# A two-layer graph network: the gate's bias goes from a TensorE product to a VectorE addition in PSUM

**Profile.** The page is one execution under the profiler, slowest core; times in us unless marked ns, Lnnn a source line. Parts: engine busy times, 40 slices in busy tenths (PEclk is TensorE's granted clock), DMA queues, the critical chain, the costliest instruction groups (busy, mean ns, idle before and its releaser), DMA issues.

```text
span 145.4 us, 3735 instructions
## 1 busy us (share of the span) xinstructions
PE 134.4 (92%) x1045; PEld 120.6 (83%) x1045; DVE 122.2 (84%) x527; ACT 104.8 (72%) x286; POOL 113.0 (78%) x212
## 2 busy tenths in 40 slices
PE   7699969999999999999999999999999998999830
PEld 2379958989898989989898989898989896989620
DVE  0999988979998989899989999998789697898760
ACT  0556764475695987699789689885698958799910
POOL 8688799995969796999999896989698936763330
PEclk9999999999999999999999999999999999999997
DMA  3798270204220527040555500422002050023143
GB/s 88 214 297 216 77 198 21 72 2 144 77 74 0 144 78 215 0 128 24 144 146 149 147 0 0 137 82 77 0 5 71 3 147 5 0 72 108 51 119 94
DMA packets 26136, 13.17 MB, mean 91 GB/s; under 512 B 889, under 2 KB 26114, under 8 KB 26114
## 3 DMA queue, kind: packets, MB, share of 16 engines
q1 hardware_dynamic: 25830, 12.78, 30.7%
q10 hardware_dynamic: 284, 0.13, 0.3%
HBM read 8.72 MB, written 4.19 MB: 89 GB/s over the span
## 4 chain that ended last, share of the span: by engine, by line
PE 79%; POOL 5%; DVE 5%; issue 3%; DMA 2%; ACT 1%; POOLq 0%; DVEq 0%
PE b_agg L1191 9%; PE b_e L1222 9%; PE b_hg L1209 9%; PE b_turn L1113 9%; PE b_v L1200 9%; PE b_pv L1231 8%; PE b_hg L1168 8%; PE b_hg L1181 8%; PE b_v L1113 5%; DMA pool_of_tiles<-in_x 2%; PE b_hg L1178 2%; POOL pool_of_tiles L400 2%; POOL pool_of_tiles L416 1%; DVE bn L745 1%; PE b_hg L1154 1%
## 5 line engine op out<-in xcount | busy, mean ns | idle before, releaser
L745 DVE BATCH_NORM_STATS2 bn<-pool_of_tiles 128x6 f32<-128x128 f32 x128 | 27.6, 277 | 3.0 <-DMA pool_of_tiles<-in_x 2.6
L409 POOL TENSOR_SCALAR pool_of_tiles<-pool_of_tiles,neg_means,roots 128x128 f32<-128x128 f32 x60 | 28.1, 480 | 1.3
L400 POOL TENSOR_SCALAR pool_of_tiles<-pool_of_tiles,neg_means,roots 128x128 f32<-128x128 f32 x60 | 27.0, 463 | 0.5
L416 POOL TENSOR_TENSOR pool_of_tiles<-att,pool_of_tiles 128x512 f32<-128x512 f32 x15 | 19.0, 1273 | 6.6 <-ACT att L509 6.6
L379 POOL TENSOR_TENSOR roots<-variances,minus_half 128x8 f32<-128x8 f32 x13 | 21.3, 1641 | 0.0
L545 ACT ACTIVATE p<-logits,neg_max 128x128 f32<-128x128 f32 x64 | 20.5, 399 | 0.6 <-DVE neg_max L843 0.6
L1191 PEld LDWEIGHTS b_agg<-vals,onehot 128*128 128x128 f32 x128 | 15.9, 191 | 4.0 <-issue 3.8
L1231 PE MATMUL b_pv<-hW,pT 128*128 128x129 f32 x128 | 17.1, 276 | 1.0 <-ACT att L509 0.7
L509 ACT ACTIVATE att<-b_pv,rinv 128x128 f32<-128x128 f32 x60 | 17.1, 373 | 1.0 <-DVE rinv L865 1.0
L1191 PE MATMUL b_agg<-vals,onehot 128*128 128x128 f32 x128 | 17.1, 277 | 0.6 <-issue 0.6
L1209 PE MATMUL b_hg<-w_hw,pool_of_tiles 128*128 128x130 f32 x128 | 17.2, 276 | 0.0
(11 more groups left out here) (148 smaller groups left out, 273.8 us busy)
## 6 DMA issues: line engine op xcount, KB each, us to landing
adj<-in_adj SPq DMA_DIRECT2D x16, 256.0 KB, 2.9
pool_of_tiles<-in_x SPq DMA_DIRECT2D x15, 256.0 KB, 2.8
out<-pool_of_tiles SPq DMA_DIRECT2D x15, 256.0 KB, 2.3
out<-pool_of_tiles SPq DMA_DIRECT2D x2, 128.0 KB, 2.8
pool_of_tiles<-in_x ACTq DMA_DIRECT2D x1, 128.0 KB, 2.9
pool_of_tiles<-in_x SPq DMA_DIRECT2D x1, 128.0 KB, 2.6
W_loop<-in_L_gnn_W_loop SPq DMA_DIRECT2D x1, 64.0 KB, 2.1
Wg_loop<-in_L_gnn_Wg_loop SPq DMA_DIRECT2D x1, 64.0 KB, 2.0
```

What stands on the lines that cost most here:

```text
L400: ins = pool.tensor_scalar(graph(xn0[r], b), graph(x[g % X_RING], b), neg_means[m][:, 0, b:b + 1], rstd[0][m][:, b:b + 1], ALU.add, ALU.mult)
L409: ins = pool.tensor_scalar(graph(xn1[r], b), graph(x1[g % Y_RING], b), neg_means[r][:, 1, b:b + 1], rstd[1][r][:, b:b + 1], ALU.add, ALU.mult)
L745: ins = nc.vector.bn_stats(bn[k][r][:, b, :], graph(tile, b))
```

**Timings so far.**

- time, median of 3: 145.92 us (145.86 to 146.8)
- the profiled execution: 147.22 us, span 145.4 us
- TensorE products busy: 134.4 us (92%)
- VectorE busy: 122.2 us (84%)
- GpSimd busy: 113.0 us (78%)
- ScalarE busy: 104.8 us (72%)
- chain that ended last: TensorE 79%, GpSimd 5%, VectorE 5%
- granted TensorE clock, mean: 0.995 of full speed

**Task.**

```python
h = relu(layernorm(x))
# layer 0: relation 1 alone; b, bg are one row each
hW = h @ W_loop.T
vals = (hW + b) * sigmoid(hW @ Wg_loop.T + bg)
x = x + relu((adj.T == 1) @ vals)          # per graph
# layer 1: attention over the graph
h = relu(layernorm(x))
h = h @ W_w.T + W_b
q, k = h @ Q_w.T + Q_b, h @ K_w.T + K_b
e = leaky_relu(q @ k.T / sqrt(128), 0.2)
a = softmax(where(adj == 0, -1e9, e))
x = x + relu(a @ h)
```

**Patch.** The bias product is taken out of the gate's products. VectorE adds the bias row to `g` in PSUM before the tanh, in all groups (for the first group to `h` and `g` together, in two halves). The three bias rows are loaded to all 128 partitions, and the three biases of the second layer also as columns; the products that made rows and columns, and the split in bf16, go. ScalarE halves the one row. ScalarE's queue issues the loads of the rows and of two weights, and the store of the last half. The order of steps in the lists of all engines is another (shown for VectorE in two groups).

```diff
 def gate_arguments(pe, S, g, vals=0, hwS=0, h_biased=0, tanh=0):
...
-    nc.tensor.matmul(g_view[:, :, :], spread[:, :], parts[:, D:2 * D].unsqueeze(1).to_broadcast([128, PER, D]),
-                     start=True, stop=False)
     for b in range(PER):
-        ins = nc.tensor.matmul(g_view[:, b, :], graph(h0T[g % 2], b), w_hg[:, D:2 * D], start=False, stop=b == PER - 1)
+        ins = nc.tensor.matmul(g_view[:, b, :], graph(h0T[g % 2], b), w_hg[:, D:2 * D], start=True, stop=True)
     ins.then_inc(S["hg"], 1)

+def bias_first_gates(dve, S, half):
+    first = half == 0
+    two = slice(graphs_of(half)[0], graphs_of(half)[-1] + 1)
+    dve.wait_ge(S["hg_first" if first else "hg"], 1)
+    dve.wait_ge(rows_moved, 1)
+    nc.vector.tensor_tensor(hg_view[:, two, :], hg_view[:, two, :], each_graph(gate_rows, 2), ALU.add)\
+        .then_inc(S["biased_first" if first else "biased"], 1)
+
+def bias_gates(dve, S, g):
+    dve.wait_ge(S["hg"], g + 1)
+    nc.vector.tensor_tensor(g_view[:, :, :], g_view[:, :, :], each_graph(gate_rows[:, D:2 * D]), ALU.add)\
+        .then_inc(S["biased"], 1)

 def gate_tanh(act, S, g, half=None):
-    act.wait_ge(S["hg_first" if first else "hg"], g + 1)
+    act.wait_ge(S["biased_first" if first else "biased"], g + 1)

+def load_rows(engine):
+    for k, name in enumerate(("L0_gnn_b_loop", "L0_gnn_bg_loop", "L1_gnn_W_b")):
+        row = t[name] if k < 2 else t[name].unsqueeze(0)
+        engine.dma_start(rows[:, k * D:(k + 1) * D], row.to_broadcast([128, D])).then_inc(rows_in, 16)
+def load_columns(engine):
+    engine.dma_start(W_wb[:, D:D + 1], t["L1_gnn_W_b"].unsqueeze(1)).then_inc(column_in, 16)
...
 def turn_score_weights(pe):
...
-    for k in range(3):
-        ins = nc.tensor.matmul(b_pv[:, 3 * D + k:3 * D + k + 1], bias_row[:, k * D:(k + 1) * D], ones[:, 0:1],
-                               start=True, stop=True)
 def query_key_products(pe):
...
-    nc.tensor.matmul(b_pv[:, 4 * D:5 * D], ones[:, :], rows[0:1, 0:D], start=True, stop=True)
...
-def fold_gate_rows(dve):
-def fold_gate_rest(dve):
+def fold_rows(act):
+    act.wait_ge(rows_in, 48)
+    nc.scalar.activation(rows[:, 0:D], rows[:, 0:D], ACT.Copy, scale=0.5).then_inc(rows_moved, 1)
...
 def vector_program(dve, S):
...
+    bias_gates(dve, S, 11)
     bias_h(dve, S, 11)
-    second_statistics(dve, S, 10)
+    steep_branch(dve, S, 8)
     gated_values(dve, S, 11)
-    take_mask(dve, S, 8)
+    invert_sums(dve, S, 7)
+    scores_to_logits(dve, S, 8)
+    hw_to_sbuf(dve, S, 9)
     first_statistics(dve, S, 14)
...
 @block.scalar
     scalar_program(act, main)
+    store_last(act, main, 1)
```

More of the change, by code:

```diff
@@ L34 @@
 HW_COLS = D + 2
-CONSTANTS = 9
+CONSTANTS = 7
 NAMES = (
@@ L142, in build @@
         W_wb = sb("W_wb", [128, D + 3])
[L143 to L149, removed]
+        WgT = sb("WgT", [128, 128])
+        QKT = sb("QKT", [128, 2 * D])
+        AC = sb("AC", [128, 2, D + 1])
+        A, C = AC[:, 0, 0:D], AC[:, 1, 0:D]
+        a_col, c_col = AC[:, 0, D:D + 1], AC[:, 1, D:D + 1]
         w_hg = sb("w_hg", [128, 2 * D])
@@ L153, in build @@
         v_bias = sb("v_bias", [128, 1])
[L154 to L157, removed]
+        rows = sb("rows", [128, 2 * D + HW_COLS])
+        gate_rows = rows[:, 0:2 * D]
+        hw_row = rows[:, 2 * D:2 * D + HW_COLS]
         over = sb("over", [128, GROUPS])
@@ L205, in graph, with each_graph @@
             return tile[:, b * D:(b + 1) * D]
-        def twice(row):
-            return row.unsqueeze(1).to_broadcast([128, 2, row.shape[1]])
+        def each_graph(row, count=PER):
+            return row.unsqueeze(1).to_broadcast([128, count, row.shape[1]])
         def by_graph(tile):
@@ L221, in build @@
         products_in = sem("products_in")
-        scores_in = sem("scores_in")
+        column_in = sem("column_in")
+        score_columns_in = sem("score_columns_in")
+        rows_moved = sem("rows_moved")
         turned = sem("turned")
@@ L311, in sync_program @@
             load_adj(sp, S, 8)
-            load_adj(sp, S, 9)
             store(sp, S, 1)
             load_x(sp, S, 12)
+            load_adj(sp, S, 9)
+            store(sp, S, 2)
             load_x(sp, S, 13)
-            store(sp, S, 2)
             load_adj(sp, S, 10)
+            load_x(sp, S, 14)
             store(sp, S, 3)
-            load_x(sp, S, 14)
             load_adj(sp, S, 11)
+            load_x(sp, S, 15)
+            store(sp, S, 4)
             load_adj(sp, S, 12)
-            store(sp, S, 4)
-            load_x(sp, S, 15)
             store(sp, S, 5)
@@ L594, in scalar_program @@
             fold_queries_keys(act)
-            one_hot(act, S, 1)
+            relu_first(act, S, 2)
+            gate_tanh(act, S, 1)
+            fold_scores(act)
             one_hot(act, S, 2)
[L597 to L600, removed]
+            relu_second(act, S, 0)
+            gate_tanh(act, S, 2)
+            mask(act, S, 1)
+            v_to_sbuf(act, S, 0)
+            relu_first(act, S, 3)
             one_hot(act, S, 3)
[L602 to L605, removed]
             one_hot(act, S, 4)
-            v_to_sbuf(act, S, 0)
             gate_tanh(act, S, 3)
+            relu_second(act, S, 1)
             relu_first(act, S, 4)
-            relu_second(act, S, 1)
+            exponentials(act, S, 0)
+            v_to_sbuf(act, S, 1)
+            one_hot(act, S, 5)
+            pT_to_sbuf(act, S, 0)
             gate_tanh(act, S, 4)
[L612 to L615, removed]
             relu_second(act, S, 2)
             relu_first(act, S, 5)
+            mask(act, S, 2)
             mask(act, S, 3)
+            v_to_sbuf(act, S, 2)
             exponentials(act, S, 1)
+            attention(act, S, 0)
+            pT_to_sbuf(act, S, 1)
+            relu_first(act, S, 6)
             relu_second(act, S, 3)
-            v_to_sbuf(act, S, 2)
-            attention(act, S, 0)
             gate_tanh(act, S, 5)
-            pT_to_sbuf(act, S, 1)
-            one_hot(act, S, 5)
             one_hot(act, S, 6)
-            relu_first(act, S, 6)
-            one_hot(act, S, 7)
+            exponentials(act, S, 2)
             v_to_sbuf(act, S, 3)
-            relu_second(act, S, 4)
-            exponentials(act, S, 2)
-            gate_tanh(act, S, 6)
             attention(act, S, 1)
@@ L635, in scalar_program @@
             relu_first(act, S, 7)
+            relu_second(act, S, 4)
             mask(act, S, 4)
+            gate_tanh(act, S, 6)
+            exponentials(act, S, 3)
+            v_to_sbuf(act, S, 4)
+            attention(act, S, 2)
+            pT_to_sbuf(act, S, 3)
             mask(act, S, 5)
-            v_to_sbuf(act, S, 4)
-            exponentials(act, S, 3)
+            one_hot(act, S, 7)
             relu_second(act, S, 5)
             gate_tanh(act, S, 7)
-            attention(act, S, 2)
@@ L699, in scalar_program @@
+            relu_second(act, S, 11)
+            gate_tanh(act, S, 13)
+            one_hot(act, S, 13)
             v_to_sbuf(act, S, 11)
+            exponentials(act, S, 10)
+            attention(act, S, 9)
             one_hot(act, S, 14)
-            exponentials(act, S, 10)
-            one_hot(act, S, 15)
-            relu_first(act, S, 15)
-            relu_second(act, S, 12)
-            attention(act, S, 9)
-            gate_tanh(act, S, 14)
-            pT_to_sbuf(act, S, 10)
+            pT_to_sbuf(act, S, 10)
@@ L708, in scalar_program @@
+            mask(act, S, 13)
+            gate_tanh(act, S, 14)
+            relu_second(act, S, 12)
+            relu_first(act, S, 15)
+            exponentials(act, S, 11)
+            one_hot(act, S, 15)
             v_to_sbuf(act, S, 12)
-            mask(act, S, 12)
-            mask(act, S, 13)
+            attention(act, S, 10)
+            gate_tanh(act, S, 15)
+            pT_to_sbuf(act, S, 11)
             mask(act, S, 14)
+            relu_second(act, S, 13)
             mask(act, S, 15)
-            relu_second(act, S, 13)
@@ L820, in hw_to_sbuf @@
             nc.vector.tensor_tensor(hW[g % 2][:, two, :], hg_view[:, two, 0:HW_COLS],
-                                    hw_row[:, :].unsqueeze(1).to_broadcast([128, len(graphs_of(half)), HW_COLS]), ALU.add)\
+                                    each_graph(hw_row, len(graphs_of(half))), ALU.add)\
                 .then_inc(S["hwS"], 1)
@@ L955, in vector_program @@
             second_statistics(dve, S, 2)
-            first_statistics(dve, S, 6)
-            bias_h(dve, S, 3)
-            gated_values(dve, S, 3)
-            take_mask(dve, S, 0)
-            steep_branch(dve, S, 0)
-            scores_to_logits(dve, S, 0)
+            bias_gates(dve, S, 3)
+            take_mask(dve, S, 0)
+            bias_h(dve, S, 3)
+            steep_branch(dve, S, 0)
+            gated_values(dve, S, 3)
+            scores_to_logits(dve, S, 0)
+            hw_to_sbuf(dve, S, 1)
@@ L971, in vector_program @@
             hw_to_sbuf(dve, S, 2)
             residual(dve, S, 4)
```

(219 more changed lines are left out.)

309 lines of the change are left out of this document (135 added, 174 removed), and 1 row of the table NAMES.

**After the run.** Change in run time: +3.2%.

The changed kernel takes 151.0 us (median of 4 runs, 150.43 to 151.67) against 146.36 us of the kernel before, measured beside it: 1.0318 times as long, with a 95% interval of 1.0254 to 1.0382. The profiled execution took 150.43 us, with a span of 148.6 us; the span before was 145.4 us. The mean granted TensorE clock was 0.994 of full speed in it and 0.972 to 0.973 in the other three runs, which took 150.93 to 151.67 us, so the trace shows the shortest of the four.

The account below looks back on a forecast made before the run. TensorE bounds the middle before the change, VectorE after it. 145.9 + 1 (middle) - 1.2 (start) - 0.3 (store) = 145.4 us, or 145.0 us with VectorE's backlog partly absorbed at the end; range 142.2 to 147.6 us.

Parts of the forecast that it names:

- The start: Before the middle: split (0.42 us), six tiny products (0.75 us), row product (0.4 us) go, half addition (about 0.4 us) comes; gain 1.2 us.
- The middle: From 30 to 120 us: the bound passes from TensorE to VectorE, with some 2 us of gaps: 91 us, loss about 1 us.
- forecast 689 ns: Each new VectorE bias addition in PSUM, priced like the masking of the scores; twelve to thirteen are 8.3 to 9.0 us.
- forecast about 89 us: VectorE's busy time in the 90 us from 30 to 120 us, up from 80.4 us through the bias additions.
- The 2.7 us that TensorE was to save in the stretch: From 30 to 120 us: 13 bias products of 0.21 us each leave TensorE, so its 90 us become 87.3 us.
- The tail: At the end: the last half's store no longer queues behind the other half's, an estimated gain of 0.3 us.
- The strongest way to end slower: VectorE, in series with the tanh, keeps 3% of gaps waiting for ScalarE: 92 to 93 us for 30 to 120 us, 147.5 us in all.

**Why the prediction was wrong.**

The prediction was 145.0 us, with a range of 142.2 to 147.6 us; the change took 151.0 us. **The cause is the three loads of a 512-byte bias row to all 128 partitions, at the start.** With these loads cut to one partition each, and all else of the change kept, the kernel took 146.69 us, 0.9993 times the kernel before (0.9962 to 1.0024), and its first residual came at 13.46 us instead of 17.39 us.

- **The start was priced at a gain of 1.2 us: this is the step that failed.** The sum counted what left the start (a split on VectorE, some small products) and the half addition that came in. It put the loads that came in at nothing, 3 x 64 KB for rows that took 3.5 KB before. The weights of the keys, behind the rows on ScalarE's queue, landed 5.47 us after their issue instead of 2.3 us. TensorE waits for them in its list, and the first residual (VectorE's addition that ends a group's first layer) came 4.0 us later, not 1.2 us earlier. Of these, 1.8 us are the later landing (8.7 us instead of 6.9 us); the rest is steps that the new order puts between these weights and the residual, and they cost nothing once the rows were cut. The last group's residual was still 3.7 us late.
- **The gain of 1.2 us was not there either.** With the rows cut to one partition the first residual came at 13.46 us, against 13.36 us in the kernel before. The prediction took steps out of the old chain, but with the new order another one ends last: VectorE has the third group's statistics ahead of the first addition, and that x landed 3.61 us after its issue, at 8.8 us.
- **It is not their place in the queue.** Moved behind the weights, on SyncE's queue, they held up the first adjacency and the third group's x instead, and the kernel took 151.65 us. The Trainium skill ("DMA: Bandwidth & Descriptors", section "Rules for kernel authors") says that loads spread over the issuing engines "all run on the same 16 DMA engines and interleave", so that this does not help bandwidth; this case's traces agree, as rows on ScalarE's queue also made SyncE's weights land in 3.1 to 4.1 us instead of 2.0 to 2.3 us.
- **Their bytes alone do not explain it.** At the 294 GB/s that the loads reached from 6 to 8 us with the rows cut, 3 x 64 KB are an estimated 0.7 us, and a weight of the same 64 KB, also 512 bytes a partition, landed in 2.0 to 2.3 us in the kernel before. In two kernels with the rows behind the weights that differ in these loads alone, 6 to 8 us brought 60 GB/s with the DMA engines busy for 0.21 of the time, and 228 GB/s at 0.79 with the rows cut to one partition. The median packet of 512 bytes took 25 ns in that stretch with the rows and 27 ns without, so the time lies between the packets and not in them. What differs from a weight is that all 128 partitions read the same 512 bytes. That this makes them slow is argued: no run loaded 128 different rows in their place, and why it is slow stays open.
- **The middle was priced at a loss of 1 us, as VectorE would run out of time. It was a gain.** The additions took 680 ns (forecast 689 ns), and VectorE rose from 80.4 to 87.7 us of the 90 us (forecast about 89 us). But TensorE stayed dense, busy for 89.83 us. Without the 15 additions the kernel took 150.57 us instead of 151.0 us, which the noise does not tell from the same. From the fourth residual to the end the changed kernel took 112.4 us and the kernel before 113.7 us, 1.3 us more.
- **The 2.7 us that TensorE was to save in the stretch came only in part.** From the fourth to the sixteenth residual the time went from 91.0 to 90.2 us. The trace has 728 products in that stretch, against 733 before: twelve bias products are gone, and the new order has put others into it, so the stretch does not hold the same work.
- **The tail was about right.** From the end of the last addition on VectorE to the end of the span it is 145.4 - 141.39 = 4.0 us before and 148.6 - 145.12 = 3.5 us after, with the last half's store on ScalarE's queue: 0.5 us, forecast 0.3 us. No run changed that store alone.
- **The strongest way to end slower was put in the wrong place.** The prediction named waits of VectorE for the tanh, with 147.5 us. VectorE's waits for the tanh went away instead: 2.2 us before, not among its waits after.

**What to carry to other kernels.**

When a change replaces a product by a row read from memory, price the load as well as the instruction: list what is issued before the first long step, and ask which load stands behind which. A bias row loaded once to each partition costs little in bytes and can still hold up what both queues load, so make it on the chip (the kernel before had a product of ones for it) or load it where nothing waits; neither was tried with this change. Where an engine goes to 97% of a stretch, follow one step from group to group before calling it the bound: a constant delay from the first group on points to the start.

**What was not expected of the hardware.**

- Three row loads of 64 KB to 128 partitions, put behind the weights on SyncE's queue and issued 0.47 us apart, landed at 7.2, 8.0 and 9.5 us, where the weights ahead of them on the same queue landed in 2.3 to 2.9 us. In a second kernel with the rows in that place the first adjacency, issued next, needed 5.83 us.
- VectorE at 29.1 to 29.4 of every 30 us did not make TensorE wait: its in-order list took in 15 additions, 10.2 us by their durations, at a cost of about 0.5 us that is not clear of noise.
- A late start can cost twice. In the changed kernel with the row loads behind the weights TensorE was idle for 4.3 us ahead of its first products of values and adjacency at 16 us; the granted clock was 0.55 from 15 to 18 us and 0.50, the level of 1.2 GHz, from 18 to 22 us, and eight of these products took 2.05 us instead of the 1.14 us of the changed kernel, whose clock was 1.00 there.
